# Twelve products of zeros in TensorE's pauses at the start of a fused attention and expert kernel

**Trace summary.** The page is one execution under the profiler, slowest core; times in us unless marked ns, Lnnn a source line. Parts: engine busy times, 40 slices in busy tenths (PEclk is TensorE's granted clock), DMA queues, the critical chain, the costliest instruction groups (busy, mean ns, idle before and its releaser), DMA issues.

```text
span 215.6 us, 3254 instructions
## 1 busy us (share of the span) xinstructions
PE 191.5 (89%) x1010; PEld 147.7 (68%) x1010; DVE 153.5 (71%) x503; ACT 67.9 (31%) x179; POOL 108.7 (50%) x151
## 2 busy tenths in 40 slices
PE   2899999999999999999999999889999999999000
PEld 2778878877876967767787786666787767777000
DVE  0536647698798798999879879978748104699970
ACT  2120322232342252252242335123131162467430
POOL 2173223223557567388367557557462750066673
PEclk9985999999999999999999999999999999999755
DMA  6999999940912843002183175390384199712201
GB/s 187 298 395 441 304 410 407 374 163 3 340 52 98 269 173 146 0 3 98 30 331 125 53 255 193 110 356 38 122 259 186 48 298 298 285 51 73 92 22 50
DMA packets 12153, 40.10 MB, mean 186 GB/s; under 512 B 1901, under 2 KB 5249, under 8 KB 10824
## 3 DMA queue, kind: packets, MB, share of 16 engines
q1 hardware_dynamic: 9520, 34.41, 44.9%
q0 software_dynamic: 2096, 5.05, 6.5%
q10 hardware_dynamic: 520, 0.44, 0.7%
HBM read 28.62 MB, written 12.62 MB: 191 GB/s over the span
## 4 chain that ended last, share of the span: by engine, by line
PE 25%; issue 25%; POOL 24%; DVE 14%; DMA 8%; ACT 2%; POOLq 1%; SPq 0%; DVEq 0%
DMA slot_rows<-disp,slot 5%; PE psTB L814 4%; POOL zw L285 3%; POOL hb L265 3%; POOL x_sb L289 3%; PE psW L900 3%; POOL slot_rows L304 3%; POOL disp L259 3%; DVE disp L775 2%; DVE stats_z L754 2%; POOL rstd_b L255 2%; POOL rstd_y L255 2%; DMA arena<-slot_rows 2%; PE psTB L833 2%; PE psKV L870 2%
## 5 line engine op out<-in xcount | busy, mean ns | idle before, releaser
L900 PE MATMUL psW<-ring 128*128 128x256 f32 x256 | 60.0, 380 | 0.0
L900 PEld LDWEIGHTS psW<-ring 128*128 128x128 f32 x256 | 47.7, 190 | 6.9 <-issue 0.9
L370 POOL DMA_INDIRECT out_x<-disp,arena x16 | 16.6, 1039 | 19.2 <-DVE disp L780 12.3
L304 POOL DMA_INDIRECT slot_rows<-disp,slot x16 | 16.2, 1015 | 13.1 <-DMA slot_rows<-disp,slot 5.1
L259 POOL TENSOR_TENSOR disp<-xres,rows 128x512 f32<-128x512 f32 x8 | 10.3, 1286 | 16.6 <-DVE o_sb L583 16.6
L814 PE MATMUL psTB<-arena,wc 128*128 128x256 f32 x64 | 17.4, 419 | 1.3 <-DVE xres L545 1.3
L877 PE MATMUL psP<-wo_sb,oT 128*128 128x264 f32 x64 | 16.0, 393 | 0.0
L870 PE MATMUL psKV<-win_sb,hd 128*128 128x512 f32 x32 | 15.1, 593 | 0.0
L814 PEld LDWEIGHTS psTB<-arena,wc 128*128 128x128 f32 x64 | 12.8, 209 | 3.2 <-issue 1.6
L390 ACT ACTIVATE x1T<-psTB 128x512 f32<-128x512 f32 x8 | 4.8, 597 | 29.9 <-PE psTB L814 29.9
L877 PEld LDWEIGHTS psP<-wo_sb,oT 128*128 128x128 f32 x64 | 11.7, 190 | 3.3 <-issue 1.4
(11 more groups left out here) (167 smaller groups left out, 413.4 us busy)
## 6 DMA issues: line engine op xcount, KB each, us to landing
ring<-in_w12in SPq DMA_DIRECT2D x8, 2048.0 KB, 8.8
slot_rows<-disp SPq DMA_DIRECT2D x8, 514.0 KB, 8.0
arena<-slot_rows SPq DMA_DIRECT2D x7, 514.0 KB, 6.0
out_x<-x_sb SPq DMA_DIRECT2D x8, 256.0 KB, 3.7
arena<-in_x_fm SPq DMA_DIRECT2D x1, 1024.0 KB, 9.0
x_sb<-in_x_tok SPq DMA_DIRECT2D x1, 1024.0 KB, 11.0
win_sb<-in_win SPq DMA_DIRECT2D x1, 640.0 KB, 6.6
rows<-in_rows SPq DMA_DIRECT2D x1, 640.0 KB, 7.8
```

Of the source, the lines that this page charges most:

```text
L304: pool.indirect_dma_start(out=xdisp, out_offset=bass.IndirectOffsetOnAxis(ap=slot[:, l, j:j + 1], axis=0), in_=disp[:, l * NJ + j, :], in_ ...
L370: pool.indirect_dma_start(out=out_rows, out_offset=bass.IndirectOffsetOnAxis(ap=slots_i[:, e, s, TOK:TOK + 1], axis=0), in_=zo[:, c:c + D] ...
L900: mm = pe.matmul(AC[:, c * D:(c + 1) * D], ring[:, e % 2, 0, t, c * P:(c + 1) * P], ring[:, e % 2, 1, t, :], start=(t == 0), stop=(t == 7))
```

**Timings so far.**

| What | Value |
|---|---|
| median of three executions | 217.71 us (217.2 to 217.72) |
| profiled execution, its own time | 217.36 us |
| its span in the profile | 215.6 us |
| mean granted TensorE clock | 0.954 |
| TensorE matmul busy | 191.5 us (89%) |
| VectorE busy | 153.5 us (71%) |
| GpSimd busy | 108.7 us (50%) |
| first weights (`wx_sb`) landed, first matmul (L921) | 3.97 us, 4.10 us |
| products of the context's representation, L926 | 1.97 us in the chain |
| TensorE's pause before L821 of tile 0, for the copy `x1T` | 0.78 us |
| TensorE's pause before L833 of tile 0, for the copy `probsT` | 0.47 us |
| preparing products L949 and L956 | 1.51 us and 1.09 us in the chain |
| first expert's weights in `ring`: landed, first used (L900) | 25.0 us, 29.71 us |

**Computes.**

```python
x = x + xattn(layernorm(x), ctx, mask, W, diagonal)
x = x + ffn(layernorm(x), ...)

def xattn(x1, x2, x2_mask, W, diagonal):
    x1_rep = relu(einsum('bld,hd->blh', x1, W))
    x2_rep = relu(einsum('bld,hd->blh', x2, W))
    scores = einsum('bih,bjh->bij', x1_rep * diagonal, x2_rep)
    alpha = softmax(scores + m[:, None, :], axis=-1)
    return einsum('bij,bjd->bid', alpha, x2)

def ffn(x, ...):
    y1 = ln(x + mha(x, ...), ln1_g, ln1_b)
    return ln(y1 + moe(y1, wg, w1, b1, w2, b2), ln2_g, ln2_b)
# moe: softmax gate, best of 8 experts, 256 slots each, h = disp @ w1 + b1, y = h @ w2 + b2
```

**Modification.** Twelve matmuls on a buffer of zeros are added to TensorE's program. They read `warm`, the buffer `hd` seen as 512 bf16 columns, which VectorE sets to zero first (`hd` gets its first real content later, at L561); they write `QV[:, 1, :]`, a bank that is written anew (with `start=True`) before anything reads it. Six stand ahead of the wait for the first weights; two each stand, in step 0, before `scores(0)`, after `router_setup` and before `attended(0)`.

```diff
+        warm = hd[:, :, :].rearrange("p c n -> p (c n)").bitcast(BF16)
...
+        s_third, s_warm = sem("third_tuple_ready"), sem("warm_ready")
...
+            dve.memset(hd[:, :, :], 0.0).then_inc(s_warm, 1)
             for n in "xhyb":
                 eps_part(n)
             dve.wait_ge(s_wm, 1)
...
+            def idle_products(n):
+                for _ in range(n):
+                    pe.matmul(QV[:, 1, :], warm[:, 0:P], warm[:, :], start=True, stop=True)
+
+            pe.wait_ge(s_warm, 1)
+            idle_products(6)
             pe.wait_ge(s_c256, 1)
             pe.wait_ge(s_wx, 16)
...
                 if k < NJ:
                     if k == 0:
+                        idle_products(2)
                         pe.wait_ge(s_x2n, 1)
                     scores(k)
...
                     router_setup()
+                    idle_products(2)
                 if k < NJ:
                     probs_transposes(k)
                 if 1 <= k <= NJ:
                     key_value_diff(k - 1)
+                if k == 0:
+                    idle_products(2)
                 if k < NJ:
                     attended(k)
```

More of the change, by code:

```diff
@@ L154, in block_kernel @@
         s_w12p, s_w12, s_bp, s_b12 = sem("w12_psum"), sem("w12_copied"), sem("b12_psum"), sem("b12_ready")
-        s_third = sem("third_tuple_ready")
+        s_third, s_warm = sem("third_tuple_ready"), sem("warm_ready")
         s_zd, s_scat = sem("dispatch_zeroed"), sem("scattered")
```

**Effect.** New time over old: 0.9885, so faster.

The changed kernel takes 215.19 us in the median of four executions, beside 217.45 us before. The ratio is 0.9885 with a 95% interval from 0.984 to 0.993: faster by about 1.2%. The medians of the second measurement, which count all executions, are 215.98 and 217.56 us and differ by 0.7%.

What follows compares the result with a forecast made beforehand. TensorE's own chain, partly at half clock, was taken to set the pace in the first 30 us; both slow stretches sum to some 5.7 us, 4 kept after delay and other waits: 213.8 us, between 212.4 and 216.6 us.

Steps and rivals of the forecast that it cites:

- The first tile's end and the second tile's start run at half the clock: TensorE, 18 to 22 us: clock 0.50 to 0.61; at full speed attended product 0.9, second tile's first product 1.9 us.
- All of that shortens the chain: First 30 us: TensorE's own chain sets the pace, so faster products there save some 5.7 us, of which 4 are kept.
- the 2.7 us forecast behind the attended product: Second tile's first product and preparing products on TensorE: 1.9 us and about 0.8 us forecast from the doubled durations.
- its reasons to keep 4 us of 5.7: The pair's delay, and the first tile also waiting for VectorE, ScalarE and loads.
- The six products ahead of the weights cost nothing and make the start fast, some 2.1 us: Before 4.1 us, while TensorE waits for weights: free; first weights' product gives 1.2 us, the context's about 0.9 us.
- What is won early reaches the end: From 20 to 195 us TensorE waits for very little, 1.3 us in its largest entry, so the gain should survive.
- the expert weights landing at 25.0 us: A limit on the gain: they are first used at 29.7 us, so at most 4.7 us can be won.
- One pair would delay the chain by up to 0.4 us: The pair before the probability transposes may delay the chain; the other two fit pauses of 0.78 and 0.47 us.
- a miss in which only the start is gained: Called a likelier miss than the chain only being delayed: about 2 us won, 215.7 us; no chance of its own given.

Runs made afterwards that it cites:

- the second measurement: The changed kernel with all twelve products, unaltered, executed twelve times beside the kernel before on the same chip: median 215.98 us beside 217.56 us, ratio 0.9909.

**Why the prediction was right, and which term was too large.**

The kernel became faster by about 1% (median 217.45 to 215.19 us; 217.56 to 215.98 us, 0.7%, when measured again), as forecast and inside the stated range of 212.4 to 216.6 us, but the forecast of 213.8 us took too much of the gain for certain. The main cause is that the six products placed in the first tile's chain keep TensorE's clock at 2.4 GHz. With those three pairs alone, and nothing ahead of the first weights, the ratio is 0.990 (0.986 to 0.993), and the granted clock, 0.50 from 14.7 to 21.6 us in the kernel before, stays at 1.00 there; the second tile's first matrix product goes from 3.76 to 1.97 us. With the same six products at 8 columns instead of 512 the clock falls again, that product takes 3.76 us, and the ratio is 0.9999. The mean clock of single executions says the same: 0.970 to 0.975 in all four with the wide pairs alone, 0.948 to 0.957 in all ten with the narrow ones. So it is the work in the array, not the instructions or their places.

Point by point:

- *The first tile's end and the second tile's start run at half the clock, and wide products in the pauses ahead would prevent it.* Right. For this stretch 3.6 us were forecast (0.9 us for the attended product, 1.9 us for the second tile's first product, 0.8 us for the preparing products), and as durations 3.4 us came with the pairs alone: 1.77 to 1.13, 3.76 to 1.97, 1.72 to 0.96 and 1.30 to 1.05 us.
- *All of that shortens the chain.* Only 2.3 us of the 3.4 us were left at the transposes of the first tile's `h`. The sum followed TensorE alone. Those transposes need `h_sb`, the first tile's normalised residual, which VectorE and GpSimd complete 4.6 us after the attended product, both in the kernel before and with the pairs alone. Before, `h_sb` was ready 1.9 us ahead of the transposes (20.72 and 22.58 us), so that of the 2.7 us forecast behind the attended product at most 1.9 us could be won. The prediction named VectorE among its reasons to keep 4 us of 5.7, without a size.
- *The six products ahead of the weights cost nothing and make the start fast, some 2.1 us.* This is the term that was too large. They cost nothing, but alone they win some 0.3%, which is not certain (ratio 0.9968, 0.9936 to 1.0001). The first weights' product took 1.10 us in one profiled execution and 2.04 to 2.05 us in four others that had the same six products ahead of it, and the context's products behind it took 1.21, 1.32, 2.01, 2.26 and 2.26 us. So the six alone do not set the moment at which the clock rises. The Trainium skill says in "TensorE: Matmul & The Clock Gate", section "Part 1: The HAM clock gate", that the window in which the chip watches activity does not restart with the kernel, so that the same kernel runs a different number of its first matmuls slowly from run to run; the five traces agree, at 1.10 against 2.04 us.
- *What is won early reaches the end.* Right from 28 us on: TensorE's largest wait from 20 to 195 us is 1.3 us in total before and after, and the 1.2 us at the first expert product are still there at 164 us, as 1.3 us. Wrong ahead of it: in the one execution in which the start was fast, the first tile's first matrix product ended 1.8 us earlier (8.06 instead of 9.85 us), but the gate's product could start only 0.3 us earlier (15.65 instead of 15.96 us), because VectorE takes the second tile's statistics first and waits for its tokens, which landed at 14.2 us. The prediction named "loads" too, and looked at the expert weights landing at 25.0 us; the load that bound in that execution was this earlier one.
- *One pair would delay the chain by up to 0.4 us.* It does in the profile after: ScalarE has written the last probabilities at 11.65 us, and the transposes start at 12.07 us, behind the pair. The other two pairs fitted: the scores still waited 0.35 us for their copy, and the second copy ended at 12.87 us, with its pair.

So of the 5.7 us of the sum, the 2.1 us of the start did not come reliably, and of the other 3.6 us some 2.3 us came. The second measurement, 215.98 us, lies close to the 215.7 us that the prediction gave to a miss in which only the start is gained; that is chance, since the opposite happened: the pairs gained, and the start did not.

In the execution with the fast start the lead turned into a new pause of 1.60 us, and the clock fell once more, from 17.7 to 21.1 us. In four other traces with the wide pairs no pause opened there and the clock did not fall, which speaks for the pause as the reason; but all four had a slow start. Six more products placed there gave the ratio 0.986 (0.983 to 0.988) in four executions, not clearly better than without them (0.989, 0.984 to 0.993), and the one trace of that kernel had no pause to fill, so this is not settled. Moving VectorE's preparation of the gate ahead of the wait, without more products, left the ratio at 0.991.

**What to carry to other kernels.**

Look for stretches where the granted clock is at its lower level and for what TensorE did ahead of them: here short pauses and products of 4 to 8 columns, and six wide products of zeros among them saved 3.4 us of TensorE's time behind them, of which some 2 us reached the end. A low clock where the engine has no work left, as here behind the last product, costs nothing. Products ahead of the first load were no sure way to a fast start here. Before counting a lead as won, look up how far ahead of its use the other engines' results are ready (1.9 us here), and the next load that they wait for. Measure such a change over ten or more executions, since the clock, and with it the time, differs from one to the next.

**What the runs showed of the hardware.**

The granted clock in the record reads 1.00 from the start of the span until its first recorded fall, also where the products run at half speed: in the kernel before, in the two kernels with nothing ahead of the weights and in four of five profiles with products ahead of them, the first weights' product took 2.04 to 2.05 us with 1.00 beside it, and 1.10 us in the fifth with the same 1.00. The duration of a known product is the better witness there.

An earlier rise came with an earlier and longer fall in one trace: in the profiled execution with the six products ahead alone, the context's products already ran fast (1.32 instead of 2.18 us), and the clock fell at 13.1 instead of 14.7 us and stayed low for 10.2 instead of 6.8 us. Why the low stretch was longer stays open. And products of nothing but zeros held the clock: all the added products multiplied zeros, and with 512 columns they kept it at 1.00 from 14.7 to 21.6 us, with 8 columns not.
